# A one-hot from slots to sources with its cells innermost, in a graph network's cell stage

## The chip, the core and the metric

One core of a Trainium2 chip runs the whole program: TensorE (PE, with its weight loads shown as PEld), VectorE (DVE), ScalarE (ACT), GpSimd (POOL) and the queues of DMAs. The metric is the device time of one execution in microseconds; lower is better.

## What is computed

Four graph layers over 3125 nodes of 128 features and 103125 edges, each with a residual sum and a layer norm. The stage of this document computes the second one, attention over the edges, and counts edges for the third and fourth:

```python
attn = jnp.einsum('ehd,ehd->eh', q[row], k[col]) / math.sqrt(HD)
edge_bias = jax.nn.silu(edge_length @ We1.T + be1) @ We2.T + be2
attn = (attn + edge_bias) * cut
attn_exp = jnp.exp(attn - jnp.max(attn, axis=0, keepdims=True))
attn_sum = jax.ops.segment_sum(attn_exp, row, num_segments=n)
out = jax.ops.segment_sum(attn[:, :, None] * v[col], row, num_segments=n)
...
agg = jax.ops.segment_sum(x[src], dst, num_segments=n)
```

## The kernel before

The nodes stand in 25 blocks of 125 sources (P) and in 49 windows of 64 destinations (D). The edges of one block and one window are a cell: 128 slots, an edge in each or nothing. `attend_by_cells` goes through the blocks j; the 49 cells of a block are taken in 13 chunks c of up to four (the last has one). I call one block a group and one chunk a step.

A gather or a scatter is a matmul with a one-hot matrix. For a chunk, POOL makes `from_src` and `from_dst` (nodes to slots, L2427 and L2432); PE spreads queries and keys to the slots (`queries`, `keys`), and DVE multiplies and sums them (`multiply`, `reduce`). In the same step a chunk that is four steps older, `late`, goes the other way: DVE makes `to_src` and `to_dst` (`gatherers`, L2345 and L2346), a one-hot row for every slot that compares its source and destination numbers in `slot_ids` with the numbers 1 to 128 in `count_b`. PE multiplies the two into the edge counts (`tallies`, L2231), ACT copies `to_src` to four bytes (`widen`, L2279), DVE weighs the values (`weigh`), and PE sums them by source (`sums`, L2220) one step later.

Each engine's program is written out in order, and semaphores tie them. In a step PE runs: length of the next chunk (L2162), queries, keys, tallies of the late chunk, its values, the bias of this chunk (L2191), the sums. DVE runs: `gatherers`, `multiply`, `weigh`, `reduce`. At the change of block the score's work is put between these: its cut, the maximum, the maximum over all slots through PE (`peak_diag`, L2201), and the difference; ACT takes the exponential (L2296), for which it loads another table, and back. `to_src`, `to_dst`, `from_src`, `hid` and `msg` have two buffers, the matmul outputs mostly one.

The line on which `to_src` is made, with the number of a slot's source repeated 128 times along the innermost run:

```python
dve.tensor_tensor(to_src[r][:, 0:m, :], rows(t["count_b"][:], m), bcast(at(0), C), ALU.is_equal)
```

Of the kernel before, what the change touches and what calls it, by code (L numbers as in the profile page):

```python
# [8 lines left out]
BF16 = mybir.dt.bfloat16  # L9
F16 = mybir.dt.float16  # L10
I32 = mybir.dt.int32
ALU = mybir.AluOpType
# [4 lines left out]
P = 125  # L17
# [3 lines left out]
C = 128  # L21
# [4 lines left out]
D = 64  # L26
SLOTS = 128
EDGE_ROW = 18
FIELDS = 5
CELLS = 4  # L30
# [9 lines left out]
def bcast(ap, n):  # L40

    return ap.unsqueeze(2).to_broadcast([ap.shape[0], ap.shape[1], n])


def rows(ap, a):

    return ap.unsqueeze(1).to_broadcast([ap.shape[0], a, ap.shape[1]])


def wait_count(eng, sem, n):  # L50

    if not isinstance(n, int) or n > 0:
        eng.wait_ge(sem, n)


class Gnn:
# [23 lines left out]
    def sem(self, ctx, name):  # L80
        s = ctx.enter_context(self.nc.semaphore(name))
        self.used.append(s)
        return s
# [1964 lines left out]
def attend_by_cells(g, q2, kv, total, peaks):  # L2048
# [8 lines left out]
    nc, NB, NW, t = g.nc, g.NB, g.NW, g.t  # L2057
# [4 lines left out]
    cells = lambda c: range(c * CELLS, min((c + 1) * CELLS, NW))  # L2062
# [3 lines left out]
    with ExitStack() as ph:  # L2066
        sb = lambda name, shape, dt=F32: ph.enter_context(g.sbuf(name, shape, dt))
        ps = lambda name, dt=F32, n=512: ph.enter_context(g.psum(name, [SLOTS, n], dt))
        sem = lambda name: g.sem(ph, name)
        two = range(2)  # L2070
# [7 lines left out]
        dots, score = sb("dots", [SLOTS, NW, H]), sb("score", [SLOTS, NW, H])  # L2078
        weight = [sb(f"weight{b}", [SLOTS, NW, H]) for b in two]
        peak, peak_col, peak_diag = sb("peak", [SLOTS, H]), sb("peak_col", [H, 1]), sb("peak_diag", [H, H])  # L2080
        to_src = [sb(f"to_src{b}", [SLOTS, CELLS, C], BF16) for b in two]
        to_src_f = [sb(f"to_src_f{b}", [SLOTS, CELLS, P]) for b in two]
        to_dst = [sb(f"to_dst{b}", [SLOTS, CELLS, D], BF16) for b in two]
        msg = [sb(f"msg{b}", [SLOTS, CELLS, W]) for b in two]
# [2 lines left out]
        bias_ps, sum_bank, tally_ps = [ps(f"bias_ps{b}") for b in two], ps("sum_bank"), ps("tally_ps")  # L2087
# [8 lines left out]
        peak_step, peak_spread, below_ready, weight_ready = sem("peak_step"), sem("peak_spread"), sem("below_ready"), sem("weight_ready")  # L2096
        v_ready, weighed, weight_kept, to_ready, to_src_out = sem("v_ready"), sem("weighed"), sem("weight_kept"), sem("to_ready"), sem("to_src_out")
        summed, sum_out, tallied, tally_out, tally_stored = sem("summed"), sem("sum_out"), sem("tallied"), sem("tally_out"), [sem(f"tally_stored{b}") for b in two]
        pool_tick = sem("pool_tick")
        TALLIES = -(-NC // PAIR)  # L2100
        block = ph.enter_context(nc.Block())

        def iterations(body):
            for j in range(NB + 2):
                body(j, j % 2, j // 2)

        def has(j):
            return not isinstance(j, int) or 0 <= j < NB

        def steps(j, b):  # L2110

            for c in range(NC):
                late = (j - 1, 1 - b, c - LATE) if c >= LATE else (j - 2, b, c + NC - LATE)
                later = (j - 1, 1 - b, c - LATE - 1) if c > LATE else (j - 2, b, c + NC - LATE - 1)
                yield c, c if has(j) else None, late if has(late[0]) else None, later if has(later[0]) else None
# [38 lines left out]
        def _(pe):  # L2157
# [65 lines left out]
            def tallies(j, b, c):  # L2223
                n = j * NC + c
                r = (b + c) % 2
                pe.wait_ge(to_ready, n + 1)
                if c % PAIR == 0:
                    wait_count(pe, tally_out, j * TALLIES + c // PAIR)
                for i in range(len(cells(c))):
                    at = (c % PAIR) * CELLS + i  # L2230
                    ins_ = pe.matmul(tally_ps[:, at * D:(at + 1) * D], to_src[r][:, i, :], to_dst[r][:, i, :], start=True, stop=True)  # L2231
                ins_.then_inc(tallied, 1)

            def body(j, b, twos):
# [24 lines left out]
        @block.scalar  # L2259
        def _(act):  # L2260
            def hidden(j, b, c):
                n = j * NC + c
                act.wait_ge(len_ready, n + 1)
                wait_count(act, biased, n - 1)
                act.activation(hid[(b + c) % 2][:, 0:wide(c)], len_ps[:, 0:wide(c)], ACT.Silu, bias=t["L1_gnn_be1"][:, 0:1])\  # L2265
                    .then_inc(hid_out, 1)

            def queries_out(j, b, c):
                n = j * NC + c
                act.wait_ge(q_ready, n + 1)  # L2270
                wait_count(act, multiplied, n - 1)
                act.copy(q_sb[(b + c) % 2][:, 0:wide(c)], q_ps[:, 0:wide(c)]).then_inc(q_out, 1)

            def widen(j, b, c):
                n = j * NC + c
                r = (b + c) % 2
                act.wait_ge(to_ready, n + 1)
                wait_count(act, summed, n - 1)
                act.copy(to_src_f[r][:, 0:len(cells(c)), :], to_src[r][:, 0:len(cells(c)), 0:P]).then_inc(to_src_out, 1)  # L2279

            def tally_done(j, b, c, twos):
                first = c // PAIR * PAIR
                act.wait_ge(tallied, j * NC + c + 1)
                wait_count(act, tally_stored[b], 16 * twos)
                lo, hi = cells(first)[0] * D, (cells(c)[-1] + 1) * D
                act.copy(tally[b][:, lo:hi], tally_ps[:, 0:hi - lo]).then_inc(tally_out, 1)

            def sums_done(j):
                act.wait_ge(summed, j * NC + NC)
                act.copy(total[:, bass.ds(j, 1), :].rearrange("p o c -> p (o c)"), sum_ps).then_inc(sum_out, 1)  # L2290

            def weights(j, b):
                act.wait_ge(below_ready, j + 1)
                wait_count(act, weight_kept, (j - 1) * NC)
                wait_count(act, weighed, (j - 1) * NC)
                act.activation(weight[b][:], score[:], ACT.Exp).then_inc(weight_ready, 1)  # L2296

            def body(j, b, twos):
                if isinstance(j, int) and j == 0:
                    hidden(0, 0, 0)  # L2300
                for slot, c, late, later in steps(j, b):
                    if slot == LATE + 1 and has(j - 2):
                        sums_done(j - 2)
                    if c is not None:
                        if c + 1 < NC:
                            hidden(j, b, c + 1)
                        elif has(j + 1):
                            hidden(j + 1, 1 - b, 0)
                        queries_out(j, b, c)
                    if slot == LATE - 1 and has(j - 1):  # L2310
                        weights(j - 1, 1 - b)
                    if late:
                        d = late[2]
                        widen(*late)
                        if d % PAIR == PAIR - 1 or d == NC - 1:
                            tally_done(*late, twos if b and slot >= LATE else twos - 1)

            iterations(body)

        @block.vector  # L2320
        def _(dve):
# [16 lines left out]
            def gatherers(j, b, c):  # L2338
                n = j * NC + c
                r = (b + c) % 2  # L2340
                wait_count(dve, tallied, n - 1)
                wait_count(dve, to_src_out, n - 1)
                m = len(cells(c))
                at = lambda f: t["slot_ids"][:, f, bass.ds(j, 1), cells(c)[0]:cells(c)[-1] + 1].rearrange("p o v -> p (o v)")
                dve.tensor_tensor(to_src[r][:, 0:m, :], rows(t["count_b"][:], m), bcast(at(0), C), ALU.is_equal)  # L2345
                dve.tensor_tensor(to_dst[r][:, 0:m, :], rows(t["count_b"][:, 0:D], m), bcast(at(1), D), ALU.is_equal)\  # L2346
                    .then_inc(to_ready, 1)

# [43 lines left out]
                dve.tensor_tensor(score[:], score[:], rows(peak_ps[b], NW), ALU.subtract).then_inc(below_ready, 1)  # L2392

            def body(j, b, twos):
                for slot, c, late, later in steps(j, b):
                    before = has(j - 1)
                    if slot == 3 and before:
                        below_peak(j - 1, 1 - b)
                    if late:
                        gatherers(*late)  # L2400
                    if slot == 0 and before:
                        score_cut(j - 1)
                    if slot == 1 and before:
                        score_peak(j - 1)
                    if c is not None:
                        multiply(j, b, c)
                    if late:
                        weigh(*late)
                    if slot == 0 and before:
                        score_gone(j - 1)  # L2410
                    if c is not None:
                        reduce(j, b, c)
                    if slot == 2 and before:
                        peak_of_all(j - 1, 1 - b)
                    if c == NC - 1:
                        score_first(j, b)

            iterations(body)

        @block.gpsimd  # L2420
# [322 lines left out]
```

## Time and profile before

| | us |
|---|---|
| median of 3 runs | 3695.84 (3691.2 to 3708.05) |
| the profiled execution | 3686.56 |
| its span | 3684.8 |
| PE busy | 2798.7 (76%) |
| POOL busy | 2199.7 (60%) |
| DVE busy | 2145.7 (58%) |
| ACT busy | 1404.1 (38%) |

The span is that of one execution. Times of rows are counted from its start. A row of a timeline has start, duration, engine, line, operation, what it writes and reads, and in brackets the idle time of its engine just before it and what ended that. TensorE's granted clock is given as a share of 2.4 GHz. The cell stage lies between about 1890 and 3272 us.

### The profile page before, as it was taken

What the parts mean: (1) busy time and instruction counts of PE and PEld (TensorE: products, weight loads), DVE (VectorE), ACT (ScalarE), POOL (GpSimd) and SP (SyncE); (2) the same over time, 40 slices, a digit from 0 to 9 for tenths busy, and PEclk for the clock granted to TensorE, in tenths of its full rate; (3) what the DMA queues carried; (4) which work ended last, traced back from release to release, by engine and by line L of the source; (5) the groups of instructions that cost most, each with busy time, mean ns of one, the idle gap of its engine ahead of it and who ended that gap; (6) DMA issues with size and microseconds to landing.
All of it is one profiled execution on the core that took longest, in us unless ns stands there. A gap on an engine that the chain in (4) does not pass through costs nothing. (4 is left out here: it accounts for less than half of the span.)

```text
span 3684.8 us, 62999 instructions
## 1 busy us (share of the span) xinstructions
PE 2798.7 (76%) x19436; PEld 2042.6 (55%) x19436; DVE 2145.7 (58%) x4031; ACT 1404.1 (38%) x2839; POOL 2199.7 (60%) x1928
## 2 busy tenths in 40 slices
PE   0004899999999999994249999999999999945680
PEld 0002555555555555553248787787788778742440
DVE  2113666666666666642616766777776776763417
ACT  1001444444444444442214544545554554530100
POOL 1052788878778888873047877877787787700000
PEclk9997999989899999997657988888898887887795
DMA  1211222222222222221041222212212121105160
GB/s 47 53 32 63 64 63 64 63 62 63 60 63 64 64 61 64 63 64 42 10 133 67 78 75 76 90 63 79 87 70 83 75 90 63 55 18 184 35 219 18
DMA packets 185461, 256.62 MB, mean 70 GB/s; under 512 B 93833, under 2 KB 148266, under 8 KB 184092
## 3 DMA queue, kind: packets, MB, share of 16 engines
q1 hardware_dynamic: 113292, 196.98, 16.0%
q0 software_dynamic: 71968, 57.04, 7.0%
q8 instruction: 117, 1.92, 0.2%
q14 instruction: 84, 0.69, 0.1%
HBM read 217.35 MB, written 35.66 MB: 69 GB/s over the span
## 5 line engine op out<-in xcount | busy, mean ns | idle before, releaser
L1973 POOL DMA_INDIRECT xa_got<-xa_table,xa_slot x825 | 1009.5, 1224 | 325.7 <-issue 204.6
L2427 POOL TENSOR_SCALAR from_src<-src_row,part 125x512 bf16<-125x512 bf16 (+1 forms) x325 | 487.0, 1499 | 311.3 <-DMA dst_row<-cell_rows 171.4
L2432 POOL TENSOR_SCALAR from_dst<-dst_row,half 128x512 bf16<-128x512 bf16 (+1 forms) x325 | 484.4, 1491 | 0.0
L2327 DVE TENSOR_TENSOR prod<-k_ps,q_cell 128x512 f32<-128x512 f32 (+1 forms) x325 | 214.1, 659 | 434.5 <-PE k_ps L2180 291.1
L2265 ACT ACTIVATE hid<-len_ps,L_gnn_be 128x512 f32<-128x512 f32 (+1 forms) x325 | 215.9, 664 | 615.3 <-PE len_ps L2162 615.0
L2220 PE MATMUL sum_bank<-msg,to_src_f 128*125 128x136 f32 x2450 | 430.4, 326 | 0.0
L2191 PE MATMUL bias_ps<-L_gnn_We_T,hid 128*128 128x8 f32 x2450 | 373.7, 278 | 0.0
L2220 PEld LDWEIGHTS sum_bank<-msg,to_src_f 128*125 128x125 f32 x2450 | 367.8, 220 | 0.0
L2191 PEld LDWEIGHTS bias_ps<-L_gnn_We_T,hid 128*128 128x128 f32 x2450 | 362.7, 226 | 4.7 <-issue 4.7
L1808 ACT ACTIVATE msg<-xa_got 125x384 f32<-125x384 f32 x275 | 143.7, 523 | 472.7 <-DVE xa_got L1902 470.9
L1896 DVE SCALAR_TENSOR_TENSOR efT<-ef_ps,L_gnn_be,gateT 128x375 f32<-128x375 f32 x275 | 166.2, 604 | 244.9 <-PE ef_ps L1711 244.8
L1711 PE MATMUL ef_ps<-h1T,L_gnn_We 128*128 128x375 f32 x550 | 237.7, 515 | 85.9 <-DVE efT L1896 85.7
L1718 PE MATMUL pre_ps<-Wn_edge,efT 128*125 128x128 f32 x1650 | 275.5, 307 | 0.0
L1728 PE MATMUL sum_ps<-msg,onehot 125*64 125x132 f32 x1650 | 269.0, 304 | 0.3 <-ACT msg L1808 0.3
L1705 PE MATMUL h_ps<-eaT,L_gnn_We 64*128 64x375 f32 x550 | 253.8, 542 | 0.7 <-ACT eaT L1792 0.6
L1718 PEld LDWEIGHTS pre_ps<-Wn_edge,efT 128*125 128x125 f32 x1650 | 219.9, 202 | 50.7 <-issue 50.7
L2170 PE MATMUL q_ps<-q,from_src 125*128 125x128 f16 x2450 | 228.5, 246 | 0.9
L2345 DVE TENSOR_TENSOR to_src<-count_b,slot_ids 128x512 bf16<-128x512 bf16 (+1 forms) x325 | 218.2, 671 | 0.0
L2356 DVE TENSOR_TENSOR msg<-v_ps,weight 128x512 f32<-128x512 f32 (+1 forms) x325 | 211.5, 651 | 9.9 <-PE v_ps L2207 9.6
L1728 PEld LDWEIGHTS sum_ps<-msg,onehot 125*64 125x64 f32 x1650 | 194.9, 147 | 36.9 <-issue 5.6
L2170 PEld LDWEIGHTS q_ps<-q,from_src 125*128 125x128 bf16 x2450 | 165.5, 110 | 89.5 <-issue 79.6
L2441 POOL COPY msg<-weight 128x32 f32<-128x32 f32 (+1 forms) x325 | 96.0, 296 | 197.7 <-issue 158.8
(359 smaller groups left out, 4943.6 us busy)
## 6 DMA issues: line engine op xcount, KB each, us to landing
counts_in<-counts_dram SPq DMA_DIRECT2D x50, 784.0 KB, 4.6
ea<-in_edge_attr_dram SPq DMA_DIRECT2D x275, 93.8 KB
src_row<-cell_rows SPq DMA_DIRECT2D x25, 896.0 KB, 4.4
dst_row<-cell_rows SPq DMA_DIRECT2D x25, 896.0 KB, 6.2
counts_dram<-tally SPq DMA_DIRECT2D x25, 784.0 KB, 3.3
src_row<-cell_rows SPq DMA_DIRECT2D x25, 672.0 KB, 4.1
dst_row<-cell_rows SPq DMA_DIRECT2D x25, 672.0 KB, 5.5
xa_got<-xa_table,xa_slot POOLq DMA_INDIRECT x825, 3.3
```

Source lines behind the costliest of these rows:

```text
L1705: pe.matmul(h1_ps[:, 0:GK * P], t["L0_gnn_We1"][:], flat(eaT, i), start=True, stop=True)\
L1711: pe.matmul(ef_ps[:, 0:GK * P], t["L0_gnn_We2"][:], flat(h1T, i), start=True, stop=True)\
L1718: ins = pe.matmul(pre_ps[0:P, k * C:(k + 1) * C], efT[:, i * GK + k, :], t["Wn1_edge"][:], start=True, stop=True)
L1728: ins = pe.matmul(sum_ps[0:R, 0:C + 4], onehot[:, k, :], msg[:, k, :], start=(k == 0), stop=(k == K - 1))
L1973: pool.indirect_dma_start(out=xa[:, k, :], out_offset=None, in_=g.xa[:, :], in_offset=bass.IndirectOffsetOnAxis(ap=xa_slot[:, k:k + 1], ax ...
L2170: ins_ = pe.matmul(q_ps[:, i * C:(i + 1) * C], from_src[(b + c) % 2][:, i * SLOTS:(i + 1) * SLOTS], q2[:, bass.ds(j, 1), u, :].rearrange(" ...
L2191: ins_ = pe.matmul(bias_ps[b][:, v * H:(v + 1) * H], hid[(b + c) % 2][:, i * SLOTS:(i + 1) * SLOTS], t["L1_gnn_We2_T"][:], start=False, st ...
L2220: ins_ = pe.matmul(sum_ps, to_src_f[r][:, i, :], msg[r][:, i, :], start=(v == 0), stop=(v == NW - 1))
L2265: act.activation(hid[(b + c) % 2][:, 0:wide(c)], len_ps[:, 0:wide(c)], ACT.Silu, bias=t["L1_gnn_be1"][:, 0:1])\
L2345: dve.tensor_tensor(to_src[r][:, 0:m, :], rows(t["count_b"][:], m), bcast(at(0), C), ALU.is_equal)
L2427: pool.tensor_scalar(from_src[(b + c) % 2][:, 0:wide(c)], src_row[0:P, span(c)], t["part1"][0:P, 0:1], None, ALU.is_equal).then_inc(src_re ...
L2432: pool.tensor_scalar(from_dst[b][:, span(c)], dst_row[:, span(c)], t["half1"][:, 0:1], None, ALU.is_equal).then_inc(dst_ready, 1)
```

## The change

`to_src` has its four cells innermost: for each slot 128 source numbers, and next to one another the four cells of the chunk. A new table, `source_of`, holds each number of `count_b` four times and is written once at the stage's start. The comparison then reads that table and, again and again, the row of four source numbers of the slot. PE and ACT read a cell of `to_src` with a step of four numbers (8 bytes); what they write is laid out as before.

```diff
-        to_src = [sb(f"to_src{b}", [SLOTS, CELLS, C], BF16) for b in two]
+        to_src = [sb(f"to_src{b}", [SLOTS, C, CELLS], BF16) for b in two]
+        source_of = sb("source_of", [SLOTS, C, CELLS], BF16)
...
-                    ins_ = pe.matmul(tally_ps[:, at * D:(at + 1) * D], to_src[r][:, i, :], to_dst[r][:, i, :], start=True, stop=True)
+                    ins_ = pe.matmul(tally_ps[:, at * D:(at + 1) * D], to_src[r][:, :, i], to_dst[r][:, i, :], start=True, stop=True)
...
-                act.copy(to_src_f[r][:, 0:len(cells(c)), :], to_src[r][:, 0:len(cells(c)), 0:P]).then_inc(to_src_out, 1)
+                act.copy(to_src_f[r][:, 0:len(cells(c)), :], to_src[r][:, 0:P, 0:len(cells(c))].rearrange("p c k -> p k c")).then_inc(to_src_out, 1)
...
-                dve.tensor_tensor(to_src[r][:, 0:m, :], rows(t["count_b"][:], m), bcast(at(0), C), ALU.is_equal)
+                dve.tensor_tensor(to_src[r][:, :, 0:m], source_of[:, :, 0:m], rows(at(0), C), ALU.is_equal)
...
             def body(j, b, twos):
+                if isinstance(j, int) and j == 0:
+                    dve.tensor_copy(source_of[:], bcast(t["count_b"][:], CELLS)).then_inc(sources_laid, 1)
+                    dve.wait_ge(sources_laid, 1)
```

The order of the instructions stays as it was on every engine but DVE, which has one more at the start of the cell stage. There DVE's rows, from the last work before the stage to the first sum of products (`dots`), were:

```order
L2028 SCALAR_TENSOR_TENSOR q<-q_sb,feature_scale,q 125x25x128
L2011 UNCONDITIONAL_BRANCH
L2320 UNCONDITIONAL_BRANCH
L2327 TENSOR_TENSOR prod<-k_ps,q_cell 128x512
L2335 TENSOR_REDUCE dots<-prod 128x32
```

and they are now:

```order
L2028 SCALAR_TENSOR_TENSOR q<-q_sb,feature_scale,q 125x25x128
L2011 UNCONDITIONAL_BRANCH
L2321 UNCONDITIONAL_BRANCH
L2397 COPY source_of<-count_b 128x512
L2328 TENSOR_TENSOR prod<-k_ps,q_cell 128x512
L2336 TENSOR_REDUCE dots<-prod 128x32
```

The copy that fills the table stands ahead of the first product. In a later step, one with a late chunk, DVE now has this order:

```order
L2346 TENSOR_TENSOR to_src<-source_of,slot_ids 128x512
L2347 TENSOR_TENSOR to_dst<-count_b,slot_ids 128x256
L2328 TENSOR_TENSOR prod<-k_ps,q_cell 128x512
L2357 TENSOR_TENSOR msg<-v_ps,weight 128x4x128
L2336 TENSOR_REDUCE dots<-prod 128x32
```

Nothing moved there; the first row reads another table.

## Rows read from the trace of the kernel before

**Rows 1.** Time per stretch by groups: length, busy us (count) per engine, clock, DMA
```profile
2008.65:3199.84 1191.19, 1111.60 (x10076) 949.77 (x10077) 850.62 (x1607) 605.51 (x1101) 920.94 (x859) 0.85 0.21 78
2445.42:2499.91 54.49, 50.97 (x459) 43.57 (x459) 38.65 (x74) 27.50 (x51) 41.80 (x40) 0.84 0.21 79
2554.39:2605.86 51.47, 47.95 (x459) 40.71 (x459) 38.65 (x74) 27.38 (x51) 41.87 (x40) 0.90 0.22 80
3090.77:3148.34 57.57, 53.90 (x458) 46.41 (x459) 38.63 (x74) 27.70 (x51) 42.00 (x40) 0.79 0.20 75
```

**Rows 2.** The same view (PE, PEld, DVE, ACT, POOL, clock) around the clock's falls
```profile
2445.42:2446.18 0.76, 0.76 (x12) 0.76 (x13) 0.75 (x2) 0.76 (x2) 0.76 (x1) 1.00 0.76 274
2446.18:2463.24 17.06, 17.06 (x101) 14.99 (x101) 7.64 (x14) 5.16 (x10) 7.54 (x8) 0.50 0.24 94
...
2555.40:2565.64 10.24, 10.24 (x60) 8.86 (x60) 4.58 (x9) 2.53 (x5) 3.98 (x5) 0.50 0.32 128
...
3091.30:3115.19 23.89, 23.89 (x143) 21.13 (x143) 10.68 (x20) 7.37 (x14) 11.23 (x12) 0.50 0.17 67
3246.38:3248.31 1.93, 1.49 (x16) 1.29 (x16) 1.37 (x3) 1.07 (x2) 0.26 (x1) 1.00 0.00 0
3248.31:3251.72 3.41, 3.09 (x24) 2.97 (x25) 1.89 (x4) 0.87 (x2) 0.20 (x1) 0.50 0.01 2
```

**Rows 3.** Timeline of PE, two blocks' change and the steps after it
```profile
2425.48 0.29 PE L2231 MATMUL tally_ps<-to_dst,to_src 128*128 128x64 bf16 x4 [0.38 <-DVE to_dst L2346]
...
2428.21 0.38 PE L2162 MATMUL len_ps<-len_row,We 9*128 9x512 bf16 x1
...
2431.42 0.27 PE L2197 MATMUL bias_ps<-ident,peak 128*8 128x128 f32 x1
...
2435.93 0.38 PE L2201 MATMUL bias_ps<-peak_diag,ones 8*128 8x8 f32 x2 [0.79 <-DVE peak_diag L2387]
...
2445.42 0.29 PE L2231 MATMUL tally_ps<-to_dst,to_src 128*128 128x64 bf16 x4 [1.76 <-DVE to_dst L2346]
...
2449.16 0.60 PE L2162 MATMUL len_ps<-len_row,We 9*128 9x512 bf16 x1
...
2455.34 0.60 PE L2162 MATMUL len_ps<-len_row,We 9*128 9x512 bf16 x1
...
2465.60 0.39 PE L2162 MATMUL len_ps<-len_row,We 9*128 9x512 bf16 x1
...
2469.00 0.39 PE L2162 MATMUL len_ps<-len_row,We 9*128 9x512 bf16 x1
```

**Rows 4.** Timeline of DVE: the stage's first product, and one step
```profile
1892.07 0.69 DVE L2327 TENSOR_TENSOR prod<-k_ps,q_cell 128x512 f32<-128x512 f32 x1 [49.55 <-ACT q_cell L2272]
...
2467.27 0.69 DVE L2327 TENSOR_TENSOR prod<-k_ps,q_cell 128x512 f32<-128x512 f32 x1 [0.65 <-PE k_ps L2180]
...
2469.67 0.42 DVE L2346 TENSOR_TENSOR to_dst<-count_b,slot_ids 128x256 bf16<-128x256 bf16 x1
```

**Rows 5.** Who waited for whom, 1950 to 3272 us: total us, times, longest us
```profile
PE tally_ps L2231 <- DVE to_dst L2346: 70.7, 94, 1.8
```

**Rows 6.** Groups of instructions by line and shape: busy us, mean ns, idle before
```profile
L2345 DVE TENSOR_TENSOR to_src<-count_b,slot_ids 128x512 bf16<-128x512 bf16 x300 | 211.1, 704 | 0.0
...
L2346 DVE TENSOR_TENSOR to_dst<-count_b,slot_ids 128x256 bf16<-128x256 bf16 x300 | 125.4, 418 | 0.0
...
L1102 DVE TENSOR_SCALAR xd<-self_loop 125x3200 f32<-125x3200 f32 x1 | 1.8, 1826 | 0.0
...
L2279 ACT CAST to_src_f<-to_src 128x500 f32<-128x500 bf16 x300 | 184.6, 615 | 52.9 <-DVE to_dst L2346 50.5 <-PE sum_bank L2220 2.2
...
L1836 ACT CAST slot_ids<-cell_ps 128x50 f32 x47 | 18.6, 396 | 0.0
```

**Rows 7.** One line's instructions: duration min/median/max in ns, first and last start
```profile
L2220 PEld LDWEIGHTS sum_bank<-msg,to_src_f x908: 187/188/333, 2201.9 to 2699.9; 128*125 128x125 f32 x182
...
L2550 PEld LDWEIGHTS agg_ps<-L_gnn_w_neigh_T,aggT x50: 308/331/336, 3433.1 to 3444.6; 128*125 128x125 f32 x50
```

More of the change, by code:

```diff
@@ L2098, in attend_by_cells @@
         summed, sum_out, tallied, tally_out, tally_stored = sem("summed"), sem("sum_out"), sem("tallied"), sem("tally_out"), [sem(f"tally_stored{b}") for b in two]
-        pool_tick = sem("pool_tick")
+        pool_tick, sources_laid = sem("pool_tick"), sem("sources_laid")
         TALLIES = -(-NC // PAIR)
```

## The prediction

> **What bounds the kernel now.** The change touches only the cell stage, so I cut that stage into its groups first (time per stretch, with the granted clock), then read one group instruction by instruction on PE and DVE, then the waits, and last the durations by shape. A group is one block of 125 sources: 13 steps of up to four cells. From 2008.65 to 3199.84 us there are 22 groups in 1191.19 us, 54.15 us each, and single groups take 51.47, 54.49 or 57.57 us, although DVE, ACT and POOL are busy for the same time in all of them [rows 1]. What differs is TensorE's clock. Once in each group it falls from 2.4 to 1.2 GHz, and it stays low for 10.24 us in the short group, 17.06 us in the usual one and 23.89 us in the long one [rows 2]: 3.05 us of group for 6.83 us of low clock, 0.447 for one. At the low clock PE is busy 17.06 of 17.06 us while DVE has work for 7.64 [rows 2], and a step takes 6.18 us, from one length matmul to the next [rows 3]. Nothing that DVE saves there counts.
>
> At the full clock a step takes 3.40 us (2465.60 to 2469.00), and 3.21 where PE waits for nothing (2428.21 to 2431.42) [rows 3]. So PE is nearly the bound there too. DVE needs 2.82 us from the product (2467.27) to the end of to_dst (2469.67 + 0.42) [rows 4]. PE's tally waits for that; behind it in PE's order stand the values, the bias, the sums and the next queries, which go through ACT to the next product. DVE's chain and PE's order thus make one loop over two steps, and to_src lies on it. POOL is busy 41.80 of 54.49 us in a group [rows 1] and runs a step ahead: its time is a floor of about 42 us a group, not yet the bound. PE's waits for to_dst come to 70.7 us in 94 places [rows 5]. Once in a group, in the step where ACT loads its tables for the exponential ahead of the queries' copy, such a wait is 1.76 us long [rows 3]; 24 of these are 42.2 us. The rest is 28.5 us, 1.19 us a group.
>
> The clock falls soon after this long wait. I call the time from the wait's end to the fall the lead. The groups of rows 1 start at the ends of such waits, so their leads are 0.53 us (3090.77 to 3091.30) with a low of 23.89 us, 0.76 us (2445.42 to 2446.18) with 17.06, and 1.01 us (2554.39 to 2555.40) with 10.24 [rows 1, 2]. In the run-out after the last block the lead was 1.93 us (3246.38 to 3248.31), the low 3.41 [rows 2]. In these rows a longer lead always goes with a shorter low: PE is then further in its order when the clock falls.
>
> **to_src, the term that the change is for.** 300 of 325 are 128x512 and take 704 ns each [rows 6]. Afterwards all operands are 16-bit numbers in runs of at least four neighbours, and no operand repeats one number along its innermost run. No two-input row of this trace has such operands. At one end the cost stays at 704 ns; at the other the row is to_dst, with half the columns, 256, in 418 ns [rows 6]. That DVE has a faster rate is seen on one input: 3200 columns in 1826 ns, 0.57 ns a column against 1.38 for to_src [rows 6]. I take 418, the row of the same kind of instruction with the same types and half the work, and count 0.26 us less per step, as neighbouring instructions overlap a little. The Trainium skill, "VectorE: DVE Perf Modes", section "Mode 2×_1P", wants 4-byte alignment for two results a cycle, and the slot numbers of block j begin 98·j bytes into a row, so by that rule odd blocks would keep 704 ns. The Trainium skill, "Vector Engine (DVE) Microarchitecture Reference", section 5.1, reports that alignment makes no difference. No run here has tried either.
>
> The 25 narrow ones (one cell) will write 128 numbers 8 bytes apart. They stand ahead of the long wait, whose end ACT sets, so what they cost more is taken up in it.
>
> **What it is worth on the path.** I followed the group from 2408 to 2446 us with to_src 0.26 us shorter. In an ordinary step at the full clock the loop gives 3.40 us and PE alone 3.2 to 3.3, so about 0.1 us goes, over four steps 0.4. Where the block changes, DVE carries the score's work too; there waits such as 0.38 us (2425.48) [rows 3] lose about 0.25 in all. That makes 0.65 by the time PE waits for peak_diag (0.79 us [rows 3]); what the step in front of it gains is given back there, as the chain to peak_diag starts at that step's queries. The long wait ends 0.26 earlier. In sum 0.9 us a group (bounds: 0.26, the long wait alone, and 1.19 + 0.26 = 1.45), 22 us over 24 groups. The 13 late steps of the run-out, with DVE the busiest, give some 3 us. What is late next is PE itself.
>
> **The other edits.** The table source_of costs one copy of 512 columns and one wait, at the stage's start, with only the first product queued behind it; DVE idles 49.55 us there [rows 4]. Without that cover it would cost 0.7 us. PE now loads the tally's stationary columns 8 bytes apart, four loads a step. Bounds: nothing, and what steps of 100 bytes cost in this trace, 331 against 188 ns for 125 columns [rows 7], 143 ns a load, 0.57 us a step. I take nothing: at 8 bytes the columns still lie close together, at 100 each lies alone, so the row is the far end. The Trainium skill, "SBUF — State Buffer", section "Door 1: The DMA port swizzle", holds that two hits on a 16-byte line keep the full rate, which would make this 0 and not 0.57 us. ACT's widening of to_src reads with the same step: 615 ns now, and the far row is 50 numbers written 98 bytes apart in 396 ns [rows 6], at most 7.9 ns each, which would make it 4.0 us. ACT is busy 27.50 of 54.49 us in a group [rows 1], so about 2 us of each step are free; I take nothing here either.
>
> **The clock multiplies it.** A group that is 0.9 us shorter ends its long wait 0.9 us earlier against the falls, each time. In this trace the lead crept from 0.76 to 1.01 us in two groups, until a low of 10.24 us set it back. With 0.9 it passes at once from about 0.6 to 1.5 and more, the side of short lows. Between the rows of 3.41 and 10.24 us I take 6.8: 54.5 less (17.06 - 6.8) x 0.447 = 4.6, less 0.9, is 49.0 us. Past a lead of 1.9 us no row tells; I let one group in four keep 17 us, 53.6. The mean is 50.15 against 54.15: 4.0 x 24 = 96 us, with the run-out about 100. The profiled execution took 3686.56 us, 1.8 more than its span, so 3587; the median of the runs lies 9.3 us above that execution, so **3596 us**.
>
> **Rivals.** *The strided load costs (slower, 17%).* PE is the bound in nearly all 13 steps, so it decides from 0.9/13 = 0.07 us a step, 17 ns a load. For it: 331 against 188 ns. Against it: 8 bytes are not 100. At half of the row's price 0.29 x 13 = 3.7 us, less 0.9: 2.8 us a group, 67 us: 3763. The whole price gives 6.5 a group, 3852.
> *to_src is no faster (10%).* Then nothing moves: 3690 to 3696.
> *Odd blocks keep 704 ns (6%),* since their slot numbers start on an odd 2-byte place. Half of everything above: 3646. This is the alignment rule of the Trainium skill, "VectorE: DVE Perf Modes", at work.
> *The direct gain alone (10%).* The lows stay at 17 us whatever the lead: 3696 - 25 = 3671.
>
> **How the numbers follow.** The forecast has 57%. Its own bounds: every low at 3.41 us, 54.5 - 6.1 - 0.9 = 47.5 a group, 160 us, 3536; and 0.26 a group with half of the lows at 10.24, some 45 us, 3650. Odd blocks, the direct gain and no gain fill up to 3700; the strided load lies above and is what is left out. Range 3535 to 3700. Half a per cent, 18 us, is about what a measurement of this kernel can tell from no change. Faster by more: 0.57 + 0.06 + 0.07 of the direct gain = 0.70. Same: 0.10 + 0.03 = 0.13. Slower: 0.17.
>
> **What would show it.** to_src at 400 to 440 ns in odd blocks as in even ones; tally loads as close together as now; ACT's widening near 615 ns; groups of 47 to 51 us, most lows under 10.3 us; waits for to_dst of about 1.5 us once a group and few others. It is wrong if to_src stays near 700 ns, if a step in which PE waits for nothing passes 3.4 us, or if the lows stay at 17 us in shorter groups.

## The result, and the profile after

The changed kernel takes 3587.69 us (median, 3566.3 to 3617.67) where the kernel before takes 3693.52 on the same chip: a ratio of 0.9715, interval 0.9638 to 0.9791. The forecast was 3596. The profiled execution took 3588.54 us, its span 3586.8 (before: 3686.56 and 3684.8). Ratios, here and below, are taken from the runs that count as fast, which are all runs of every kernel but e2, where they are six of ten.

First the stage. The last exponential follows the first after 24 groups; here a group is counted from one exponential to the next. Time per stretch before, over all 24 (columns as in [rows 1]):

```profile
1950.05:3242.22 1292.17, 1203.74 (x10895) 1029.18 (x10895) 922.71 (x1743) 655.31 (x1189) 987.73 (x925) 0.85 0.20 75
```

The same view after, over all 24, then of four single groups, and then, in pairs, from the end of a wait to the clock's fall and over the low behind it:

```profile
1949.61:3146.70 1197.09, 1143.46 (x10895) 989.20 (x10895) 868.61 (x1743) 668.27 (x1189) 967.49 (x925) 0.88 0.22 81
2312.97:2360.93 47.96, 44.60 (x460) 38.09 (x459) 37.21 (x74) 27.79 (x50) 41.09 (x40) 0.96 0.23 88
2658.87:2705.68 46.81, 45.04 (x465) 38.91 (x465) 35.73 (x74) 27.93 (x51) 40.76 (x40) 0.96 0.25 90
2604.23:2658.87 54.64, 51.41 (x455) 44.49 (x453) 37.22 (x74) 28.11 (x51) 41.09 (x40) 0.82 0.20 77
2065.32:2122.72 57.40, 56.17 (x460) 49.06 (x459) 35.43 (x74) 28.41 (x50) 40.99 (x40) 0.74 0.20 73
...
2262.46:2263.24 0.78, 0.78 (x7) 0.55 (x8) 0.36 (x2) 0.13 (x1) 0.06 (x1) 1.00 0.00 0
2263.24:2270.07 6.83, 6.83 (x47) 6.14 (x45) 3.00 (x8) 5.70 (x9) 3.62 (x4) 0.50 0.29 118
2319.28:2321.27 1.99, 1.99 (x22) 1.99 (x23) 1.95 (x4) 1.14 (x2) 1.61 (x2) 1.00 1.00 400
2321.27:2324.68 3.41, 3.41 (x27) 2.72 (x25) 1.16 (x3) 1.82 (x3) 1.19 (x2) 0.50 0.70 284
2610.55:2611.40 0.85, 0.85 (x13) 0.85 (x13) 0.81 (x2) 0.85 (x2) 0.85 (x2) 1.00 1.04 413
2611.40:2628.47 17.07, 17.07 (x101) 15.00 (x102) 7.19 (x14) 5.31 (x10) 7.66 (x9) 0.50 0.20 79
2003.63:2003.83 0.20, 0.20 (x2) 0.20 (x3) 0.00 (x0) 0.00 (x0) 0.06 (x1) 0.99 0.00 0
2003.83:2034.55 30.72, 30.72 (x186) 26.83 (x186) 14.23 (x29) 13.89 (x23) 16.53 (x15) 0.50 0.23 89
```

95.1 of the 98 us of span were gained here: a group takes 49.88 us on average, not 53.84. (The last of the 24 already runs out and is shorter, 48.74 us before and 41.35 after; the other 23 gained 3.81 us each.) DVE is busy 54 us less in all, yet those 23 still differ by their clock, from 46.8 to 57.9 us. The rows in pairs show where the clock falls (answering to [rows 2]). It is no longer one fall after the long wait in every group. Of 26 lows that begin before 3110 us, 16 begin within 0.91 us of the end of the wait for peak_diag (as at 2263.24), 6 within 2 us of the end of the long wait (2321.27, 2611.40), the rest elsewhere or after a shorter wait. Most last 3.41 or 6.83 us, two last 17.07 and three 30.72. In the 24 groups the clock is low for 283 us in all, before for 390.

Timeline of PE after, answering to [rows 3]:

```profile
2262.46 0.38 PE L2202 MATMUL bias_ps<-peak_diag,ones 8*128 8x8 f32 x2 [0.91 <-DVE peak_diag L2388]
...
2273.24 0.32 PE L2232 MATMUL tally_ps<-to_dst,to_src 128*128 128x64 bf16 x4 [0.54 <-DVE to_dst L2347]
...
2278.92 0.38 PE L2163 MATMUL len_ps<-len_row,We 9*128 9x512 bf16 x1
...
2282.24 0.38 PE L2163 MATMUL len_ps<-len_row,We 9*128 9x512 bf16 x1
...
2319.28 0.32 PE L2232 MATMUL tally_ps<-to_dst,to_src 128*128 128x64 bf16 x4 [1.70 <-DVE to_dst L2347]
```

An ordinary step takes 3.32 us (2278.92 to 2282.24) and PE has no gap in it; before it was 3.40. The long wait is 1.70 us where the clock is high (1.57 in an even block, at 2367.12). Where a low that began at peak_diag lies ahead of it, as at 2273.24, slow matmuls fill part of it and 0.54 us are left.

Who waited for whom, 1950 to 3180 us, answering to [rows 5]:

```profile
PE tally_ps L2232 <- DVE to_dst L2347: 34.5, 66, 1.7
```

Groups of instructions by line and shape, answering to [rows 6]:

```profile
L2280 ACT CAST to_src_f<-to_src 128x500 f32<-128x500 bf16 x300 | 198.0, 660 | 26.7 <-DVE to_dst L2347 26.5
...
L2346 DVE TENSOR_TENSOR to_src<-source_of,slot_ids 128x512 bf16<-128x512 bf16 x300 | 152.0, 507 | 0.0
```

The line of `to_src` in two neighbouring groups, the first of an even block and the second of an odd one (ns min/median/max), and then the tally's weight loads over the stage:

```profile
L2346 DVE TENSOR_TENSOR to_src<-source_of,slot_ids x13: 415/417/694, 2266.0 to 2310.8; 128x512 bf16<-128x512 bf16 x12, 128x128 bf16<-128x128 bf16 x1
...
L2346 DVE TENSOR_TENSOR to_src<-source_of,slot_ids x13: 439/550/730, 2313.1 to 2358.8; 128x512 bf16<-128x512 bf16 x12, 128x128 bf16<-128x128 bf16 x1
...
L2232 PEld LDWEIGHTS tally_ps<-to_dst,to_src x1225: 110/118/152, 1951.3 to 3172.2; 128*128 128x128 bf16 x175
```

The mean of 507 ns hides two values, 417 in even blocks and 550 in odd ones, in all 25 blocks alike. The weight loads have a median of 118 ns; before it was 98.

### The profile page after: what moved, and what is told of

It is laid out like the page before. It is cut to its first block and busy times, and to the rows that moved or that the text cites. A ratio compares the mean times of both kernels' runs of the same rounds, so it can differ in the third digit from the quotient of the medians.

```text
span 3586.8 us, 63001 instructions
## 1 busy us (share of the span) xinstructions
PE 2746.8 (77%) x19436; PEld 2007.2 (56%) x19436; DVE 2089.2 (58%) x4032; ACT 1419.7 (40%) x2839; POOL 2179.0 (61%) x1928
## 5 line engine op out<-in xcount | busy, mean ns | idle before, releaser
L2221 PE MATMUL sum_bank<-msg,to_src_f 128*125 128x136 f32 x2450 | 403.3, 311 | 0.0
L2192 PE MATMUL bias_ps<-L_gnn_We_T,hid 128*128 128x8 f32 x2450 | 358.7, 272 | 0.0
L2192 PEld LDWEIGHTS bias_ps<-L_gnn_We_T,hid 128*128 128x128 f32 x2450 | 347.4, 218 | 4.7 <-issue 4.7
L2221 PEld LDWEIGHTS sum_bank<-msg,to_src_f 128*125 128x125 f32 x2450 | 342.3, 207 | 0.0
L2280 ACT CAST to_src_f<-to_src 128x500 f32<-128x500 bf16 (+1 forms) x325 | 205.2, 632 | 27.2 <-DVE to_dst L2347 27.1
L1802 ACT ACTIVATE h1T<-h_ps,L_gnn_be 128x375 f32<-128x375 f32 x275 | 161.9, 589 | 128.3 <-PE h_ps L1705 128.1
L2336 DVE TENSOR_REDUCE dots<-prod 128x32 f32<-128x512 f32 (+1 forms) x325 | 209.9, 646 | 0.5
```

Source lines behind the costliest of these rows:

```text
L2192: ins_ = pe.matmul(bias_ps[b][:, v * H:(v + 1) * H], hid[(b + c) % 2][:, i * SLOTS:(i + 1) * SLOTS], t["L1_gnn_We2_T"][:], start=False, st ...
L2221: ins_ = pe.matmul(sum_ps, to_src_f[r][:, i, :], msg[r][:, i, :], start=(v == 0), stop=(v == NW - 1))
```

## The experiments

Three questions: what sets the two values of to_src (e1), whether the gain is DVE's time or the layout (e2, e3), and how much of it is direct and how much the clock's (e4 to e12).

### The odd start: e1

```diff
-    t["slot_ids"] = keep("slot_ids", [SLOTS, 2, NB, NW], BF16)
+    t["slot_ids"] = keep("slot_ids", [SLOTS, 2, NB, NW + NW % 2], BF16)
...
```

The line that counts the filled slots passes over the added number.

> The changed kernel with one thing more: slot_ids has 50 instead of 49 numbers in a row of a block, so that the four source numbers of every chunk begin on a multiple of 4 bytes. In the changed kernel to_src took 416 ns in even blocks and 549 ns in odd ones (medians). Theory (the odd start sets it): 416 ns in all blocks, odd ones too. Rival (something else that alternates, such as the buffer or POOL): odd blocks stay at 549 ns. Time: at the full clock PE is without gaps in most steps of the changed kernel (3.32 us a step), so 0.13 us less on DVE in 12 blocks can be worth at most about 0.5 us of an odd block directly, 6 us in all: 3575 to 3590, unless the lows of the clock come out otherwise (each us of low clock is worth about 0.42 us).

The line of `to_src` in an even group and in the odd one behind it:

```profile
L2346 DVE TENSOR_TENSOR to_src<-source_of,slot_ids x13: 411/416/724, 2060.1 to 2104.5; 128x512 bf16<-128x512 bf16 x12, 128x128 bf16<-128x128 bf16 x1
...
L2346 DVE TENSOR_TENSOR to_src<-source_of,slot_ids x13: 412/415/590, 2106.9 to 2152.0; 128x512 bf16<-128x512 bf16 x12, 128x128 bf16<-128x128 bf16 x1
```

The odd blocks are as fast as the even ones, so the start of the four slot numbers on an odd 2-byte place is the cause. In time nothing is to be seen: 3590.33 us, just outside what was expected, ratio 0.9694 (0.9646 to 0.9743) against 0.9715.

### DVE's time or the layout: e2 and e3

e2 keeps the layout and makes the comparison slow again, e3 keeps the old layout and makes it fast:

```diff
-        source_of = sb("source_of", [SLOTS, C, CELLS], BF16)
+        source_of = sb("source_of", [SLOTS, C, CELLS])
```

> The layout of the changed kernel without its faster comparison: the table source_of is kept in 4-byte numbers, everything else is as in the changed kernel. Expected: to_src back at about 704 ns in all blocks, while PE and ACT still read it with a step of 8 bytes. Theory (the layout costs nothing that ends late: the tallies take 0.135 instead of 0.126 us of a step): 3685 to 3705 us, as the kernel before, lows of 17 us in most groups. Rival (the strided loads and the widening, 660 instead of 615 ns, cost on the path): 16 ns a load are 0.064 us a step, 0.8 us a group, and the lead becomes shorter: 3710 to 3770.

```diff
-                dve.tensor_tensor(to_src[r][:, 0:m, :], rows(t["count_b"][:], m), bcast(at(0), C), ALU.is_equal)
+                dve.tensor_tensor(to_src[r][:, 0:m, 0:D], rows(t["count_b"][:, 0:D], m), bcast(at(0), D), ALU.is_equal)
...
```

> The kernel before, its layout kept, with only the first 64 of the 128 source numbers compared (the other half of to_src is set to zero once and stays so, so the sums and the counts of sources 65 and up are left out). to_src then takes about 418 ns in all blocks, as to_dst does. Theory (the time of DVE alone carries the gain): 3560 to 3600 us, as the changed kernel. Rival (the layout itself brings part of it): clearly above the changed kernel, 3620 or more.

By line and shape, e2:

```profile
L2346 DVE TENSOR_TENSOR to_src<-source_of,slot_ids 128x512 bf16<-128x512 f32 x300 | 212.6, 709 | 0.0
```

and e3:

```profile
L2345 DVE TENSOR_TENSOR to_src<-count_b,slot_ids 128x256 bf16<-128x256 bf16 x300 | 131.0, 437 | 0.0
```

e3 takes 3594.92 us, ratio 0.9717 (0.9683 to 0.975): DVE's time alone gives the whole gain, to within the interval. (It saves in all blocks, so e1 is its nearer match.) e2 takes 3677.53 us (median of all ten runs, 3624.88 to 3710.57), ratio 0.9907 (0.9866 to 0.9948): at most 1.3% below the kernel before, and a little below both expectations. A loss from the layout of the rival's size, 3710 us or more, is excluded. Why it came out a little faster than the kernel before is open: the one execution that was traced, of 3704.68 us, has 424 us of low clock in its 24 groups, more than the 390 before. e11 asks the same where hardly a low covers the answer.

### A busier PE: e4 and e5

If the clock is what matters, then the kernel before should become faster when PE is given useless work in its waits, with DVE as it was:

```diff
+            def busy(bank, times, j, b, c):
+                for k in range(times):
+                    v, at = cells(c)[k % CELLS], k % CELLS * C
+                    pe.matmul(bank[:, at:at + C], from_dst[b][:, v * SLOTS:(v + 1) * SLOTS], kv[:, v, 0:C], start=True, stop=True)
...
-                pe.wait_ge(to_ready, n + 1)
...
+                if beside:
+                    busy(tally_ps, 24, *beside)
+                pe.wait_ge(to_ready, n + 1)
...
                     if slot == 2 and has(j - 1):
+                        if c is not None:
+                            pe.wait_ge(q_out, j * NC + c + 1)
+                            busy(q_ps, 10, j, b, c)
                         peaks_spread(j - 1, 1 - b)
```

> The kernel before with matmuls whose results are overwritten: 24 of 128 columns in the long wait ahead of the tallies (about 1.35 us at the full clock), 10 ahead of the wait for peak_diag (0.56 us). PE does more work and idles less. Theory (the clock falls because of these two waits, and a us of low clock costs 0.40 us of group): the lows shrink or go, groups of 47.3 to 50 us instead of 54.5, time 3520 to 3590 us. Rival (the lows do not depend on these waits): lows of 17 us stay, and the added matmuls cost up to 1 us a group: 3690 to 3720.

Time per stretch in e4, two groups:

```profile
2244.61:2291.52 46.91, 45.01 (x494) 38.58 (x493) 38.60 (x74) 27.36 (x50) 42.38 (x40) 1.00 0.25 90
2346.04:2400.55 54.51, 52.62 (x494) 45.49 (x493) 38.66 (x74) 27.69 (x51) 42.24 (x40) 0.84 0.22 77
```

3608.69 us, ratio 0.976 (0.972 to 0.9799): 34 matmuls more in a group, no work less, and most of the change's gain (91 us against 106). The time was missed by 19 us, as 7 of the 24 groups kept a low of 17.07 us and took 54.5 us as before. Two groups have no low at all, most others lows of 3.41 us; in all the clock is low for 198 us, where it was 390. The 24 stand in the first late step, one step ahead of the long wait, which shrank to 0.68 us.

e5 adds the same matmuls to the aligned kernel of e1.

> The aligned kernel with the same added matmuls at the same places as in the run of the kernel before with a busier PE (24 and 10). It parts the direct gain of the faster to_src from what the clock gives, since both have the same work on PE. In that run a group with a low of 3.55 us took 47.93 us and one with 17.07 us 54.51. Theory (direct gain of about 0.9 us a group, as the prediction had it, the rest of the gain was the clock's): groups of 46.8 to 47.3 us at such a short low, 3570 to 3600 us against 3609. Rival (the direct gain is 2 us a group or more): below 3565. Second rival (once PE is kept busy, DVE's saving is worth nothing): 3600 to 3620.

A group of e5 without a low:

```profile
2146.13:2191.91 45.78, 44.53 (x495) 38.78 (x494) 35.49 (x74) 27.78 (x50) 40.90 (x40) 1.00 0.25 92
```

3511.69 us, ratio 0.9504 (0.9471 to 0.9538). The groups speak for the theory and the time for the rival: without a low the faster to_src is worth 46.91 - 45.78 = 1.13 us a group, 27 us in all; the time is 97 us below that of e4. The rest is the clock once more, low for 56 us in e5 and for 198 in e4. PE's work is the same in both, so a small direct gain was multiplied a second time.

### One wait or both: e6 and e7

e6 fills the wait for peak_diag alone, with 14 matmuls.

> The aligned kernel with 14 added matmuls (0.78 us at the full clock) ahead of the wait for peak_diag alone. In the changed kernel and in the aligned one many lows begin 44 to 46 us after the exponential, at the wait for peak_diag (0.9 us of idle PE), and stay 6.83 us. Theory (that wait sets these falls): such lows go, groups with them come from 47 to 45 or 46 us, 3545 to 3580 us. Rival (the fall moves on to the long wait three steps later, and lows of 10 to 17 us come back): 3590 to 3630.

The same view of e6, from the end of a long wait to the clock's fall, and the low behind it, twice:

```profile
2054.73:2056.55 1.82, 1.82 (x21) 1.82 (x22) 1.78 (x4) 1.14 (x2) 1.75 (x2) 1.00 0.90 347
2056.55:2059.96 3.41, 3.41 (x28) 2.72 (x26) 0.88 (x4) 1.53 (x3) 0.89 (x2) 0.50 0.83 341
2201.32:2203.32 2.00, 2.00 (x22) 2.00 (x23) 1.97 (x4) 1.13 (x2) 1.75 (x2) 1.00 0.93 362
2203.32:2230.63 27.31, 27.31 (x168) 23.86 (x167) 10.73 (x22) 9.28 (x16) 13.65 (x14) 0.50 0.10 40
```

No low begins at peak_diag any more. All 23 moved on to the long wait, as the rival had it: 19 begin within 2.10 us of its end, four while it lasts. Most are short: with leads of 1.32 to 1.99 us all 15 lows last 3.41 us. With leads of 2.00 to 2.10 us the three lows last 20.48 or 27.31. The time, 3578.52 us, lies in the theory's range all the same; its ratio of 0.9698 (0.966 to 0.9737) can't be told from e1. So taking away the falls at one wait did not show as a gain.

e7 fills both, with the 24 now in the second late step:

```diff
-                        tallies(*late)
+                        tallies(*late, (j, b, c) if slot == LATE + 1 and c is not None else None)
...
+                            busy(q_ps, 14, 0, j, b, c)
```

The third argument, new here, is the place in the bank from which `busy` overwrites.

> The aligned kernel with 14 added matmuls ahead of the wait for peak_diag and 24 (1.35 us) in the long wait itself, which lies in the step of the second late chunk and not in that of the first, where the earlier runs had them. Theory (these two waits are what makes the clock fall, and low clock is what is left to gain): hardly a low any more, groups of 45.5 to 47 us, 3490 to 3550 us. Rival (lows come whatever stands in these waits): 3590 to 3620.

Time per stretch in e7, one of the 20 groups without a low:

```profile
2013.19:2059.13 45.94, 44.95 (x498) 39.00 (x497) 35.61 (x74) 27.70 (x51) 40.85 (x40) 1.00 0.25 91
```

Timeline of PE in e7, at the filled wait and in a later step:

```profile
2479.07 1.50 PE L2200 MATMUL tally_ps<-kv,from_dst 128*128 128x128 f16 x24
2480.80 0.32 PE L2240 MATMUL tally_ps<-to_dst,to_src 128*128 128x64 bf16 x4 [0.23 <-DVE to_dst L2358]
...
2486.47 0.39 PE L2163 MATMUL len_ps<-len_row,We 9*128 9x512 bf16 x1
...
2487.47 0.29 PE L2240 MATMUL tally_ps<-to_dst,to_src 128*128 128x64 bf16 x4
2487.60 0.39 PE L2214 MATMUL v_ps<-kv,from_dst 128*128 128x128 f16 x4
...
2489.79 0.39 PE L2163 MATMUL len_ps<-len_row,We 9*128 9x512 bf16 x1
```

3499.26 us, ratio 0.9455 (0.9438 to 0.9471), and hardly a low left, 19 us in the 24 groups. The theory holds: with these two waits filled, the clock hardly falls any more. It beats both kernels by far.

### to_dst as well: e8

```diff
-        to_dst = [sb(f"to_dst{b}", [SLOTS, CELLS, D], BF16) for b in two]
+        to_dst = [sb(f"to_dst{b}", [SLOTS, D, CELLS], BF16) for b in two]
...
-                    ins_ = pe.matmul(tally_ps[:, at * D:(at + 1) * D], to_src[r][:, :, i], to_dst[r][:, i, :], start=True, stop=True)
+                    ins_ = pe.matmul(tally_ps[:, at * D:(at + 1) * D], to_src[r][:, :, i], to_dst[r][:, :, i], start=True, stop=True)
...
-                dve.tensor_tensor(to_dst[r][:, 0:m, :], rows(t["count_b"][:, 0:D], m), bcast(at(1), D), ALU.is_equal)\
+                dve.tensor_tensor(to_dst[r][:, :, 0:m], source_of[:, 0:D, 0:m], rows(at(1), D), ALU.is_equal)\
```

> As the run with both waits filled, and to_dst with its cells innermost too (256 columns, read from the same table): its 418 ns should come to about 280 in all blocks. Theory (PE bounds the ordinary step at 3.32 us, so more time of DVE can only be gained at the change of block): up to 0.3 us a group, 0 to 10 us below the run with both waits filled. Rival (DVE's loop still sets the step): 0.14 us in 9 steps, 25 us or more below it.

A group of e8, time per stretch:

```profile
2047.87:2094.48 46.61, 46.09 (x498) 40.32 (x497) 34.28 (x74) 27.71 (x51) 40.55 (x40) 1.00 0.26 90
```

and a step of it on PE:

```profile
2479.79 0.39 PE L2163 MATMUL len_ps<-len_row,We 9*128 9x512 bf16 x1
...
2480.79 0.40 PE L2240 MATMUL tally_ps<-to_dst,to_src 128*128 128x64 bf16 x4
2481.02 0.40 PE L2214 MATMUL v_ps<-kv,from_dst 128*128 128x128 f16 x4
...
2483.23 0.39 PE L2163 MATMUL len_ps<-len_row,We 9*128 9x512 bf16 x1
```

Neither theory: 3513.01 us, ratio 0.9498 (0.9482 to 0.9514), 14 us slower than e7. DVE saved its 0.13 us (to_dst 284 ns), but the four tallies take 0.23 us on PE (2480.79 to 2481.02) and not 0.13 (2487.47 to 2487.60 in e7), and the step 3.44 and not 3.32. to_src is what the tally loads as weights, to_dst is what it streams: here the streamed operand pays for a step of 8 bytes.

### The change at the full clock: e9 to e12

With both waits filled as in e7, four kernels can be compared group by group without a low.

> The kernel before with both waits filled, as in the run that took 3499 us on the aligned kernel, where 21 of 24 groups had no low at all and took about 45.92 us. The difference of the two at the full clock is the change's direct gain alone. From two groups without a low in the runs with the other filling (46.91 before, 45.78 aligned) it is 1.1 us a group. Theory (direct gain 0.9 to 1.2 us a group, the rest was the clock's): groups of 46.8 to 47.1 us, 3520 to 3530 us. Rival (the slower to_src is what lets the clock fall, filled waits or not): lows of 3.4 us and more return in most groups, 3540 to 3600 us.

> The changed kernel as it is (odd blocks at 549 ns) with both waits filled. At the full clock this gives the price of the odd start, which the lows hid before. Theory (PE bounds the ordinary step, the 0.13 us count only at the change of block): odd groups 0.1 to 0.5 us longer than even ones, 3500 to 3506 us. Rival (they count in every step): 1.6 us in odd groups, 3518 us.

> The layout alone (source_of in 4-byte numbers, to_src about 681 ns) with both waits filled. Against the kernel before with both waits filled it is the price of the layout at the full clock. Theory (a tally's load costs 2 to 4 ns more at a step of 8 bytes, the rest is hidden): 0 to 0.3 us a group, 0 to 7 us. Rival (the strided loads and the longer widening are on DVE's loop there): 0.8 us a group or more, 20 us.

> The old layout with 64 of the 128 source numbers compared (the counts and sums of the others are left out) and both waits filled: to_src takes about 416 ns and is read without a step. Against the aligned kernel with both waits filled (45.92 us a group) it is the price of the layout with the fast comparison. Theory: tallies 0.116 instead of 0.130 us a step, 0.17 us a group, 3493 to 3499 us. Rival (the layout costs more where PE is the bound): 45.2 us a group or less, 3480 us.

Time per stretch, one group without a low of each; e9, and behind it its PE at the start of that group and three steps on:

```profile
2012.02:2059.00 46.98, 45.27 (x498) 38.76 (x498) 38.65 (x74) 27.29 (x51) 42.28 (x40) 1.00 0.23 89
...
2012.40 0.39 PE L2162 MATMUL len_ps<-len_row,We 9*128 9x512 bf16 x1
...
2020.71 0.39 PE L2162 MATMUL len_ps<-len_row,We 9*128 9x512 bf16 x1
...
2024.02 0.39 PE L2162 MATMUL len_ps<-len_row,We 9*128 9x512 bf16 x1
...
2027.58 0.38 PE L2162 MATMUL len_ps<-len_row,We 9*128 9x512 bf16 x1
```

e10, an even and an odd group:

```profile
2330.11:2376.01 45.90, 44.92 (x498) 38.98 (x497) 35.59 (x74) 27.69 (x50) 40.74 (x40) 1.00 0.24 92
2376.01:2422.55 46.54, 45.19 (x498) 39.01 (x497) 37.21 (x74) 27.69 (x51) 41.33 (x40) 1.00 0.24 90
```

e11, and behind it PE's tally of the chunk with one cell and the length matmul after it:

```profile
2143.65:2190.90 47.25, 45.49 (x499) 39.06 (x498) 38.88 (x74) 27.81 (x50) 42.27 (x40) 1.00 0.24 89
...
2142.08 0.22 PE L2240 MATMUL tally_ps<-to_dst,to_src 128*128 128x64 bf16 x1 [0.17 <-DVE to_dst L2358]
...
2144.17 0.39 PE L2163 MATMUL len_ps<-len_row,We 9*128 9x512 bf16 x1
```

e12:

```profile
2046.04:2091.65 45.61, 44.75 (x499) 38.75 (x498) 35.30 (x74) 27.16 (x51) 40.70 (x40) 1.00 0.24 92
```

| both waits filled | to_src, ns | us of a group without a low | median us |
|---|---|---|---|
| e9, the kernel before | 683 | 46.98 | 3528.66 |
| e11, layout alone | 682 | 47.25 | 3550.05 |
| e10, the changed kernel | 417 / 549 | 45.90 / 46.54 | 3517.84 |
| e7, aligned | 416 | 45.94 | 3499.26 |
| e12, saving alone | 415 | 45.61 | 3486.81 |

e9 came out as its theory had it, groups and time; lows of 3.41 or 6.83 us remain in 9 of its groups. The odd groups of e10 lie between its theory (0.1 to 0.5 us) and its rival (1.6), though its median stands at the rival's 3518. e12, expected at about 45.75 us a group, is a little below. Read from the groups: the time saved on DVE is worth 46.98 - 45.61 = 1.37 us. The layout costs 0.27 us with the slow comparison (e11 - e9) and at most 0.33 with the fast one (e7 - e12; e12 also halves the row of one cell, 218 ns against 284 in the kernel before). The odd start costs 0.64 us in an odd group, so 0.32 on average. The change's own direct gain is 46.98 - (45.90 + 46.54)/2 = 0.76 us a group, 18 us in 24.

The medians say less than the groups. e7 ran on another chip than e9 to e12; by the ratios to the kernel before on the same chip, e7 and e12 can't be told apart (0.9455 and 0.9462), and e10 (0.9525) is some 26 us slower than e7, where the groups give 8. That is in part lows: in the traced executions 9 groups of e10 and 3 of e7 have one of 3.41 us, which costs about 1.55 us (47.45 against 45.90 us), and the first group of e10, in which the clock is still low from before the stage, is 5.6 us longer. By the median e11, 21 us above e9, stands at its rival, by the groups at its theory. No trace explains these 21 us: the 24 groups of the traced executions take 1142.6 us in e11 and 1142.8 in e9. I go by the groups, where the clock is the same.

## Why the prediction came out close

**The bound.** A low costs about what the prediction had: groups without one take 46.98 us before (e9, with its waits filled) and were 53.84 on average, 0.42 us for one of low clock against 0.447. After the change PE bounds the ordinary step (3.32 us). Before, it did so in every second one only: in e9 steps of 3.31 and 3.56 us take turns (2020.71, 2024.02, 2027.58). One number was misread: 3.21 us for a step in which PE waits for nothing ended at the transposition and not at the next length matmul [rows 3]; such a step takes 3.31 us. Against the 3.32 us after the change, 0.08 of the 3.40 us was to be had, and 0.24 where a step took 3.56.

**to_src at 418 ns: half missed.** Even blocks 417, odd ones 550. The rival of the odd blocks named the right cause and the wrong size. The Trainium skill, "VectorE: DVE Perf Modes", section "Mode 2×_1P", wants 4-byte alignment, by which odd blocks would have kept about 700 ns; "Vector Engine (DVE) Microarchitecture Reference", section 5.1, says that alignment makes no difference. The measurement stands between them: e1 shows that it matters, and 550 ns that about half of the gain (704 to 417 ns) is kept without it.

**0.9 us a group directly.** Measured 0.76 (e9, e10), in the bounds of 0.26 to 1.45, but as a sum of other terms: 1.37 for DVE's time, less 0.32 for the odd start and about 0.3 for the layout, which I had priced at nothing. Of the terms for DVE's time the ordinary steps were the one mis-sized: 0.4 forecast, but between e9 and e10 0.24 in each of three steps of an even group; the step with the long wait gave 0.23 (forecast 0.26) and one at the change of block 0.25.

**The layout at nothing: mis-sized.** It is about 0.3 us a group, some 7 us in all. The weight loads went from 98 to 118 ns, the widening from 615 to 660, the row of to_src with one cell from 284 to 440 ns. About half of it comes with that last row. I had it taken up in the long wait; it is not. In e11 PE waits 0.17 us for its tally and starts the next length matmul 0.52 us after the exponential (2144.17 - 2143.65), in e9 0.38 (2012.40 - 2012.02), and the step with the long wait, next but one, stays as long (5.71 and 5.67 us). Most of the rest is 0.01 to 0.03 us in the ordinary steps; whether the loads or something else sets that, the runs don't tell. It is far from 0.57 us a step, the bound from steps of 100 bytes: the slower rival fell.

**The clock multiplies it.** This carried the forecast, and it held in size: 4.0 us a group forecast, 3.96 measured. Taking 46.98 us (e9) and 46.22 (e10, the mean of even and odd) as the groups without a low, the lows cost 6.86 us a group before and 3.66 after. So by this estimate 24 x 3.20 = 77 us of the 95 came from the clock, 18 directly. That the clock alone can do it, e4 shows with the DVE of the kernel before; that a direct gain is multiplied, e5 against e4.

**How it multiplies: missed.** I had each fall stay behind the long wait, with a longer lead and a low of 6.8 us, and one group in four at 17. Instead most falls moved to the wait for peak_diag, which is 0.91 us long now and 0.79 before, and was followed by none before; lows of 30.72 us came, longer than any of [rows 2]. And a longer lead gives a shorter low only up to 1.99 us (e6); just beyond, it jumps to 20.48 and more. The low time fell to 11.8 us a group and not to the 9.35 that three groups at 6.8 and one at 17 make, but it cost 3.66/11.8 = 0.31 us for one and not 0.447, as a low of 6.83 us that begins at peak_diag lies over the long wait, where PE had nothing to do (2273.24). The one at 2655.77 costs about 1.3 us, 0.19 for one: 0.91 in the even group behind it, which has no other low (46.81 us against 45.90 in e10), and 0.42 ahead of that group (3.55 us from the wait's end to the exponential, 2655.32 to 2658.87, against 3.13 a group later). Two errors offset each other here, so the close number owes something to luck. The long wait is 1.57 to 1.70 us where no low covers it, not 1.5. Why a low ends when it does, and why its start changes from one wait to the other, is open.

**The other rivals.** No gain at all and the direct gain alone (3671) fell: to_src is faster and the lows did not stay at 17 us. No delay shows from the copy that fills the table: DVE idled 11.36 us just before the first product, until ACT had copied the queries, and the first exponential begins at 1949.61 us, before at 1950.05.

## What to carry to other kernels

Where TensorE's clock falls in short waits, first ask what the kernel would take without the falls: fill the waits with matmuls whose results are overwritten, and read single groups at the same clock. Here that showed a change of 0.76 us a group behind a gain of 3.96, and it was worth more than the change itself. For a one-hot by comparison, put the cells innermost with 16-bit operands and start every run on a 4-byte place; here that paid for the operand that the matmul loads as weights, and not for the one that it streams (e8).

## What was not expected

- A run of four 16-bit numbers that starts on an odd 2-byte place costs DVE 133 ns in 128 runs (550 against 417), about 1 ns a run.
- The streamed operand at a step of 8 bytes costs a matmul of 64 columns about 25 ns ((0.23 - 0.13)/4, e8 against e7); the weights at the same step cost little (118 ns a load against 98, and a step of 3.32 us against 3.31 in e12). The Trainium skill, "SBUF — State Buffer", section "Door 1: The DMA port swizzle", holds that two hits on a 16-byte line keep the full rate. The weights come near to that, the streamed operand does not.
- 38 useless matmuls in a group make the kernel before 4.4% faster (e9, ratio 0.9561, 0.9544 to 0.9579), more than the change did.
